# A tail that shares its sums between three engines, and half a shared unit moved ahead of the first expert tile

## The edit

Batches 1 and 5 are summed by GpSimd, batch 0 by TensorE, and five by VectorE, two of these between its shared products. The first half of batch 4's shared unit is made behind the first tile's transposes. The result rows are weighed and scattered by halves, the two parts of `add_attention` stand in successive tiles, and the opening's instructions stand in another order on VectorE, ScalarE and TensorE. The core of the diff (a rename and waits that follow from it are left out):

```diff
-ADD_AT = {NORMAL_FROM + (b + 1) * TPB: b for b in range(BATCH)}
-BIAS_AT = {j + 2: b for j, b in ADD_AT.items()}
+SCALE_AT = {NORMAL_FROM + (b + 1) * TPB: b for b in range(BATCH)}
+ADD_AT = {j + 1: b for j, b in SCALE_AT.items()}
+BIAS_AT = {j + 2: b for j, b in SCALE_AT.items()}
...
-SUMMED = {1: EARLIER + 3, 2: EARLIER + 6, 3: EARLIER + 9, 5: EARLIER + 12, 6: EARLIER + 14, 7: EARLIER + 16}
-SUMS = (0, 4)
+SUMMED = {2: EARLIER + 3, 3: EARLIER + 6, 4: EARLIER + 9, 6: EARLIER + 12, 7: EARLIER + 14}
+DOWN_FREE = {6: EARLIER + 1, 7: EARLIER + 4}
+POOL_SUMS = {1: EARLIER, 5: EARLIER + 4}
+SUMS = (0,)
...
-LOADS = (1, 2, 3, 0, 4, 5, 6, 7)
-STORES = (1, 2, 3, 0, 5, 6, 4, 7)
+LOADS = (1, 2, 3, 4, 5, 0, 6, 7)
+STORES = (2, 1, 3, 4, 6, 5, 0, 7)
...
@@ shared_banks
+            if (b, c) == (AHEAD, 0):
+                return bank[0], bank[1]
...
@@ gpsimd
             def scatter_rows(j):
-                pool.wait_ge(e_yev, j + 1)
                 for s in range(SUB):
+                    pool.wait_ge(e_yev, SUB * j + s + 1)
...
+            def add_experts(n, b):
+                pool.wait_ge(x_add, POOL_SUMS[b])
+                pool.wait_ge(y_in[b], 16)
+                for k in range(TOP):
+                    if k:
+                        pool.wait_ge(f_pool, TOP * n + k)
+                    nc.gpsimd.tensor_tensor(batch(x_all, b), batch(x_all, b), y_in_sb[b][:, k, :, :], ALU.add).then_inc(f_pool, 1)
+
+            for n, b in enumerate(POOL_SUMS):
+                add_experts(n, b)
...
@@ scalar
             a_normal(1)
-            a_out(1)
...
             gelu(0)
+            a_out(1)
...
             rows_high(0)
+            shared_gate(AHEAD, 0)
             for j in range(EXPERT_TILES):
...
-                else:
-                    weigh_rows(j - 1)
...
+            weigh_rows(EXPERT_TILES - 2)
             weigh_rows(EXPERT_TILES - 1)
...
-            for b in range(AHEAD, BATCH):
+            shared_gate(AHEAD, 1)
+            for b in range(AHEAD + 1, BATCH):
...
@@ vector
             a_stats(0)
+            a_moments(0)
             a_stats(1)
             a_shifts(0)
             a_normal(0)
+            a_moments(1)
...
+            a_stats(2)
             a_shifts(1)
             a_normal(1)
-            a_stats(2)
...
-            choose(0)
+            logits_out(0)
+            dve.wait_ge(a_stat, 3)
+            moment_sums(tiles_of(2), a_step)
+            best_values(0)
+            moment_parts(tiles_of(2), a_step, 2)
+            best_places(0)
+            variance(tiles_of(2), a_step, 2, a_var)
+            choices(0)
...
             rows_low(0)
+            shared_product(AHEAD, 0)
             for j in range(EXPERT_TILES):
...
+                if j in SCALE_AT:
+                    scale_attention(SCALE_AT[j])
                 if j in ADD_AT:
                     add_attention(ADD_AT[j])
...
-            for b in range(AHEAD, BATCH):
-                if b == BATCH - 1:
-                    add_experts(1)
+            shared_product(AHEAD, 1)
+            for b in range(AHEAD + 1, BATCH):
                 if b >= AHEAD + 2:
                     add_shared(b - 2)
+                if b == BATCH - 1:
+                    add_experts(3)
                 shared_product(b, 0)
                 shared_product(b, 1)
-            add_experts(2)
+                if b == BATCH - 2:
+                    add_experts(2)
             add_shared(BATCH - 2)
-            add_experts(3)
+            add_experts(4)
             add_shared(BATCH - 1)
-            for b in (5, 6, 7):
+            for b in (6, 7):
                 add_experts(b)
...
@@ tensor
             logits(0)
+            pe.wait_ge(w1_low, 1)
+            hidden_high(0)
+            hidden_high(1)
+            hidden_low(0)
+            hidden_low(1)
             transposes(1)
-            pe.wait_ge(w1_low, 1)
-            hidden(0)
-            hidden(1)
-            logits(1)
...
                     hidden(m + 2)
+                if m == 0:
+                    logits(1)
...
             slot_transposes(0)
+            shared_up(AHEAD, 0)
             for j in range(EXPERT_TILES - 1):
...
-            for b in range(AHEAD, BATCH):
+            shared_up(AHEAD, 1)
+            for b in range(AHEAD + 1, BATCH):
                 for c in range(CS):
                     shared_up(b, c)
-                if b > AHEAD:
-                    shared_down(b - 1)
+                shared_down(b - 1)
```

More of the change, by code:

```diff
@@ L197, in block_kernel @@
         best_at = best_at.bitcast(u32)
-        ended, begun = (e1_sb[n][:, 0:EXPERT_TILES * E] for n in (1, 2))
+        ended, since = (e1_sb[n][:, 0:EXPERT_TILES * E] for n in (1, 2))
         e2_sb = [sb(f"down{k}", [P, W_ALL]) for k in range(WEIGHT_RING)]
@@ L231, in block_kernel @@
         e_up, e_gate, e_act, e_y, e_bias, e_yev = sems("e_up", "e_gate", "e_act", "e_y", "e_bias", "e_yev")
-        f_sum, f_out, stored = sems("f_sum", "f_out", "stored")
+        f_sum, f_out, f_pool, stored = sems("f_sum", "f_out", "f_pool", "stored")
         y_in = [sem(f"y_in{b}") for b in range(BATCH)]
@@ L313, in load_weights @@
                 if j >= WEIGHT_RING:
-                    sp.wait_ge(e_yev, j - WEIGHT_RING + 1)
+                    sp.wait_ge(e_yev, SUB * (j - WEIGHT_RING + 1))
                 sp.dma_start(e1_sb[k][:, :], expert1_rows[rows, :]).then_inc(e_w1[k], 16)
@@ L347, in _ @@
                     sp.wait_ge(x_add, SUMMED[b])
+                elif b in POOL_SUMS:
+                    sp.wait_ge(f_pool, TOP * (list(POOL_SUMS).index(b) + 1))
                 else:
@@ L543, in expert_gate @@
                 act.wait_ge(e_up, m + 1)
+                if m == 0:
+                    act.wait_ge(d_act, CS * AHEAD + 1)
                 nc.scalar.activation(egate[:, m % 4, :], bank[UP_BANKS[m % 4]][:, 0:SLOTS], ACT.Gelu,
@@ L549, in weigh_rows @@
                 for n in range(SUB):
-                    last = nc.scalar.activation(ys_sb[:, j % RESULT_RING, n, :], ys_sb[:, j % RESULT_RING, n, :], ACT.Copy,
-                                                scale=xs_sb[j % ROW_RING][:, n, D + 1:D + 2])
-                last.then_inc(e_yev, 1)
+                    nc.scalar.activation(ys_sb[:, j % RESULT_RING, n, :], ys_sb[:, j % RESULT_RING, n, :], ACT.Copy,
+                                         scale=xs_sb[j % ROW_RING][:, n, D + 1:D + 2]).then_inc(e_yev, 1)
             for b in range(BATCH):
@@ L598, in _, with begun, settle, step @@
             steps = [0]
-            def step(ins):
+            def begun(ins):
                 steps[0] += 1
                 ins.then_inc(r_step, 1)
+            def settle():
                 dve.wait_ge(r_step, steps[0])
-            def moments(at, counter, n, made):
+            def step(ins):
+                begun(ins)
+                settle()
+            def moment_sums(at, counter):
                 even, odd = stats[:, at, 1], stats[:, at, 4]
@@ L609, in moments, with moment_parts @@
                 nc.vector.tensor_tensor(var_eps[:, at], stats[:, at, 2], stats[:, at, 5], ALU.add).then_inc(counter, 1)
+            def moment_parts(at, counter, n):
                 dve.wait_ge(counter, 6 * n + 3)
@@ L613, in moments, with variance @@
                 nc.vector.tensor_scalar(mean[:, at], mean[:, at], 0.5, None, ALU.mult).then_inc(counter, 1)
+            def variance(at, counter, n, made):
                 dve.wait_ge(counter, 6 * n + 6)
                 nc.vector.scalar_tensor_tensor(var_eps[:, at], diff[:, at], 0.25, var_eps[:, at], ALU.mult, ALU.add).then_inc(made, 1)
+            def moments(at, counter, n, made):
+                moment_sums(at, counter)
+                moment_parts(at, counter, n)
+                variance(at, counter, n, made)
             def a_stats(g):
@@ L622, in a_stats, with a_moments @@
                 last.then_inc(a_stat, 1)
+            def a_moments(g):
                 dve.wait_ge(a_stat, g + 1)
-                moments(at, a_step, g, a_var)
+                moments(tiles_of(g), a_step, g, a_var)
             def a_shifts(g):
@@ L672, in over_e, with logits_out, best_values, best_places @@
                     return ap.unsqueeze(1).to_broadcast([P, E, self.n])
-            def choose(g):
+            def logits_out(g):
                 q = Group(g)
                 dve.wait_ge(a_lg, ready(g))
-                step(nc.vector.tensor_tensor(q.lg.rearrange("p (t e) -> p t e", e=E), q.bank[:, 0:E * q.n].rearrange("p (t e) -> p t e", e=E),
-                                             br.unsqueeze(1).to_broadcast([P, q.n, E]), ALU.add))
+                begun(nc.vector.tensor_tensor(q.lg.rearrange("p (t e) -> p t e", e=E), q.bank[:, 0:E * q.n].rearrange("p (t e) -> p t e", e=E),
+                                              br.unsqueeze(1).to_broadcast([P, q.n, E]), ALU.add))
+            def best_values(g):
+                q = Group(g)
+                settle()
                 for t in range(q.n):
```

(42 more changed lines are left out.)

## The computation

```python
xn = _layernorm(x, axis=-1)                         # x: (8, 512, 128)
# attention: q, k, v are two-layer MLPs with gelu
scores = jnp.einsum('bid,bjd->bij', q, k) / scale
out = jnp.einsum('bij,bjd->bid', scores * tril, v)
attn = layernorm(out) * ln_w + ln_b
# feed-forward: shared unit (HS = 256) and experts (E = 12, HR = 384, top 2)
ys = _geglu(xf @ Ws1 + bs1) @ Ws2 + bs2
top_val, top_idx = jax.lax.top_k((xf @ Wr + br) / TAU, 2)
top_w = jax.nn.softmax(top_val, axis=-1)
yr = sum over the two chosen experts of top_w * (_geglu(xf @ We1[e] + be1[e]) @ We2[e] + be2[e])
x = x + attn + (ys + yr)
```

## Where the time went without the edit

| | us |
|---|---|
| time, median of 3 runs | 304.34 |
| profiled execution: its own time | 304.73 |
| its span | 302.9 |
| busy: TensorE, VectorE, ScalarE, GpSimd | 290.1, 235.8, 204.3, 168.9 |
| GpSimd's first scatter of rows starts | 19.48 |
| first expert product starts | 110.91 |
| last scatter starts; loads of the expert rows are issued from | 277.11; 279.40 |
| first shared product of the tail starts | 274.14 |
| ScalarE's last copy (0.60) starts | 297.65 |

### Profiler output for the unedited kernel

The page is one execution under the profiler, slowest core; times in us unless marked ns, Lnnn a source line. Parts: engine busy times, 40 slices in busy tenths (PEclk is TensorE's granted clock), DMA queues, the critical chain, the costliest instruction groups (busy, mean ns, idle before and its releaser), DMA issues.

```text
span 302.9 us, 6965 instructions
## 1 busy us (share of the span) xinstructions
PE 290.1 (96%) x2223; PEld 267.3 (88%) x2223; DVE 235.8 (78%) x677; ACT 204.3 (67%) x449; POOL 168.9 (56%) x170
## 2 busy tenths in 40 slices
PE   7899899999999979999999999999999999999992
PEld 7767678779999979999999999999999999998870
DVE  4988975769466749888888888888888888864692
ACT  2688668651223436999898989898989887874201
POOL 3638787777777705587555555555555555565000
PEclk9799999999999999999999999999999999999998
DMA  7915364111559630878777778777778777711896
GB/s 195 314 38 151 104 253 126 54 56 63 156 156 282 267 90 20 250 234 265 241 250 238 250 241 249 245 248 241 246 246 250 241 250 242 228 44 47 277 370 185
DMA packets 40533, 59.85 MB, mean 198 GB/s; under 512 B 5361, under 2 KB 24433, under 8 KB 40273
## 3 DMA queue, kind: packets, MB, share of 16 engines
q1 hardware_dynamic: 35696, 49.44, 52.9%
q0 software_dynamic: 4800, 9.97, 9.1%
HBM read 45.24 MB, written 15.17 MB: 199 GB/s over the span
## 4 chain that ended last, share of the span: by engine, by line
PE 52%; POOL 16%; DVE 15%; issue 9%; DMA 3%; ACT 2%; SPq 0%; POOLq 0%; DVEq 0%; ACTq 0%
POOL slot_x L384 16%; PE bank L1170 15%; PE bank L961 10%; PE bank L962 9%; PE bank L963 9%; DVE wide L885 3%; PE bank L1147 3%; PE bank L1093 2%; DVE x_all L803 2%; DVE qT_all L800 2%; DVE xT_lo L874 2%; DMA x_all<-in_x 1%; DVE xT_lo L879 1%; PE bank L1218 1%; DMA slot_x<-wide,slot 1%
## 5 line engine op out<-in xcount | busy, mean ns | idle before, releaser
L390 POOL DMA_INDIRECT result<-h_sb,wide x86 | 87.2, 1014 | 67.6 <-ACT h_sb L550 53.3
L961 PE MATMUL bank<-xT_hi 128*128 128x256 f32 x258 | 83.3, 323 | 2.3 <-DVE xT_lo L879 1.3
L1170 PE MATMUL bank<-down,wide 128*128 128x128 f32 x516 | 78.3, 275 | 0.2 <-DVE wide L885 0.2
L384 POOL DMA_INDIRECT slot_x<-wide,slot x64 | 63.1, 986 | 23.1 <-issue 18.1
L544 ACT ACTIVATE gate_sb<-bank,down 128x256 f32<-128x256 f32 x129 | 61.0, 474 | 21.7 <-PE bank L963 21.2
L963 PE MATMUL bank<-xT_hi,xT_lo 128*128 128x256 f32 x258 | 72.8, 282 | 0.0
L962 PE MATMUL bank<-xT_lo,xT_hi 128*128 128x256 f32 x258 | 72.6, 281 | 0.0
L1170 PEld LDWEIGHTS bank<-down,wide 128*128 128x128 f32 x516 | 68.2, 191 | 0.4 <-DVE wide L885 0.4
L885 DVE SCALAR_TENSOR_TENSOR wide<-bank,down,gate_sb 128x256 f32<-128x256 f32 x129 | 61.7, 479 | 6.1 <-ACT gate_sb L544 4.4
L961 PEld LDWEIGHTS bank<-xT_hi 128*128 128x128 f32 x258 | 49.2, 191 | 4.3 <-DVE xT_lo L879 4.3
L962 PEld LDWEIGHTS bank<-xT_lo,xT_hi 128*128 128x128 f32 x258 | 49.1, 190 | 0.0
(11 more groups left out here) (127 smaller groups left out, 495.0 us busy)
## 6 DMA issues: line engine op xcount, KB each, us to landing
up<-in_expert SPq DMA_DIRECT2D x43, 384.0 KB, 3.3
down<-in_expert SPq DMA_DIRECT2D x43, 259.0 KB, 3.9
wide<-slot_x SPq DMA_DIRECT2D x43, 132.0 KB
wide<-result SPq DMA_DIRECT2D x8, 512.0 KB, 8.2
out<-x_all SPq DMA_DIRECT2D x8, 256.0 KB, 3.5
slot_x<-in_pads SPq DMA_DIRECT2D x12, 132.0 KB
x_all<-in_x SPq DMA_DIRECT2D x3, 512.0 KB, 6.1
wide<-wide SPq DMA_DIRECT2D x3, 512.0 KB, 3.9
```

The source lines that it names most:

```text
L384: nc.gpsimd.indirect_dma_start(slot_x, bass.IndirectOffsetOnAxis(ap=slot[:, k, t:t + 1], axis=0), wide[k][:, t, :], None).then_inc(pushed[ ...
L390: nc.gpsimd.indirect_dma_start(result, bass.IndirectOffsetOnAxis(ap=xs_sb[j % ROW_RING][:, s, D:D + 1].bitcast(u32), axis=0), ys_sb[:, j % ...
L961: mm(dst, w_high, x_high, start=True, stop=False)
L1170: last = mm(bank[u][:, s * D:(s + 1) * D], eact[:, u, c, s * P:(s + 1) * P], e2_sb[j % WEIGHT_RING][:, W_DOWN + c * D:W_DOWN + (c + 1) * D ...
```

## On the chip

New time over old: 0.989, so faster.

The changed kernel takes 300.98 us (median of four, 300.75 to 301.36) against 304.39 us for the kernel before (303.99 to 304.73): a ratio of 0.989, with a 95% interval of 0.9872 to 0.9907. The profiled execution took 300.81 us, its span is 299.0 us.

The account below looks back on a forecast made before the run. The prediction took the kernel's end to be bound by TensorE and then by the sums that follow. From 304.34 us it took 3.8, added 0.45 and 1.0, and took 0.5: about 301.4 us, within 299.8 to 303.2.

Parts of the forecast that it names:

- Even tile steps: In the expert tiles: spreading the adds evenly brings nothing, as the tiles leave TensorE almost no wait; put at 0.
- The new division of the sums: In the tail: with half a shared unit made ahead, the end moves earlier by some 3.8 us.
- the half unit made ahead: In the tail: six products of 0.23 us, or 1.4 us, leave TensorE's work there.
- the new sums: In the tail: TensorE sums one batch fewer; 2.4 us of the 3.8 us forecast there.
- GpSimd's four adds: In the tail: they make some of VectorE's 0.68 us adds wait, charged at 1.0 us, an estimate.
- The half unit in front of the first tile: Ahead of the first expert tile: 1.4 us of products partly fill TensorE's 0.92 us idle, costing about 0.45 us.
- The reordered opening: In the opening: may bring the first scatter forward by 0.5 us, as TensorE works while it waited before.

## Afterwards

### Why the prediction was right in its time and wrong in its reasons

The forecast was 301.4 us (its terms give 301.49), within 299.8 to 303.2, and 300.98 was measured. The near hit is luck. The forecast took almost the whole gain from the tail and none from the expert tiles. The chip shows the reverse: **the cause of the gain is that the two parts of the attention's add stand in successive tiles.** This alone, done in the kernel before, took it from 304.40 to 300.64 us; undone alone in the changed kernel, it took that from 300.98 to 303.84.

*Even tile steps bring nothing, since the tiles leave TensorE almost no wait.* This is the step that failed: the term was put at 0 and measured 3.4 us. It fits the waits of the products: from 111 to 274 us 1.5 us in all, 0.9 of it in front of the first tile. But most of the waiting doesn't appear there; it stood in the row of the weight loads. The waits view of before, from 115 to 270 us, for the products and for their weight loads (who waited for whom, us in total, times, longest):

```profile
PE bank L961 <- DVE xT_lo L879: 0.3, 1, 0.3
...
PEld bank L961 <- DVE xT_lo L879: 3.1, 9, 0.5
```

Eight of the nine are spaced by four tiles, as the eight batches' adds are. VectorE was busy about 88% of the tiles (74.69 of 85 us from 115 to 200), which looked like room, but 1.37 us of adds in one tile of 3.7 us was more than that tile had. Each of these eight places made its four tiles 0.42 us longer, together 3.4 us.

The Trainium skill's page "Perfetto Trace Analysis", section "Identifying the Most-Contended Engine", says that the busy share of the products is not a good measure of how close TensorE is to its roofline, and that the busy share of the weight loads is one of the two to use instead. The trace agrees: from 115 to 200 us the products are busy 84.13 us before and 85.00 after, while the weight loads, which show about twice that change, go from 83.17 to 84.82 us.

*The new division of the sums (two batches to GpSimd, one to TensorE, five to VectorE) and half a shared unit made ahead of the first tile shorten the end by 3.8 us, less 1.0 us for collisions.* From the last tile's rows to the end it was 28.48 us before and 28.37 after: 0.1 us instead of 2.8. This step failed too. The 3.8 us held 1.4 us for the half unit made ahead and 2.4 us for the new sums, and putting only the old sums back into the changed kernel (299.55 us) parts them. With the old sums and the half unit ahead this stretch is 27.1 us (270.79 to 297.9), so the half unit, with the scatter by halves, gives the 1.4 us that were forecast; with the new sums 1.3 us of it are given back. The forecast had taken the rows as there when an engine is free for them. They were not: VectorE's program had batch 2's rows in front of its last two shared products, so it waited 2.68 us for the load, and TensorE then 2.23 us for the products. In the old order the batch whose load comes first was VectorE's own, and the wait was 0.69 us. How much of the 1.4 us between 299.55 and 300.98 is this order, and how much GpSimd's adds, stays open: no run kept the new division and gave VectorE the rows that come first.

*GpSimd's four adds cost 1.0 us by keeping VectorE waiting.* The mechanism was right and the size too small: both of VectorE's pairs that overlap them were slowed, from 1.41 to 1.65 and to 2.67 us, which is 1.5 us, and leaving the four adds out brought the kernel to 298.91 us, 2.07 us less. That a GpSimd instruction which reads SBUF and a VectorE instruction with two inputs in SBUF contend is what the Trainium skill's page "SBUF — State Buffer", section "Who interferes with whom", states; the trace agrees, with the 2.67 us pair beside GpSimd's 2.94 us.

*The half unit in front of the first tile costs 0.45 us.* From the first tile's transposes to its first product it was 1.37 us and is 1.65: 0.28 us. This step held; the charge was somewhat too high.

*The reordered opening brings 0.5 us.* The first scatter does start 0.77 us earlier in the trace of the changed kernel (18.71 against 19.48). But in the kernel before with only the add split over two tiles, whose opening is the old one, it starts at 18.60, and in the four traces with the new opening at 18.50 to 18.85. The windows view of the opening (start and end, length, busy us and counts of TensorE, its weight loads, VectorE, ScalarE and GpSimd, then TensorE's granted clock, here 0.86 and 1.00, DMA share, GB/s) has the kernel before first:

```profile
8.00:20.00 12.00, 10.78 (x56) 8.30 (x57) 10.22 (x53) 8.01 (x17) 5.25 (x5) 0.86 0.72 200
```

and the run with only the split:

```profile
8.00:20.00 12.00, 11.01 (x78) 8.49 (x76) 11.33 (x59) 8.49 (x20) 6.06 (x5) 1.00 0.73 194
```

So the profiled execution before had a slower TensorE in its opening, and the old opening without that was as early as the new one. That the reordering brings anything is not shown; it was not run alone.

Added up from the measured medians: the add split over two tiles 3.8 us (3.2 of it seen in the tiles of its trace); half unit, opening and the scatter by halves together 1.1 us (from 300.64 with only the split to 299.55 with all but the new sums); the new sums minus 1.4 us. That is 3.4 us. The forecast gain of 2.9 us came close because two misses of like size have opposite signs: the tiles gave 3.8 us that were put at nothing, and the new sums, which were to give 1.4 us (2.4 less 1.0), cost 1.4.

### What to carry to other kernels

Where TensorE is the limit, read the idle time of its weight loads beside that of its products; a small wait that returns at a fixed spacing names the work that returns at that spacing, and work on a feeding engine wants to be spread evenly over the steps, even where that engine's mean load leaves room (here 88%). Before work is moved off an engine in a tail, ask when its data land and what stands behind the wait in the same engine's order. GpSimd is no free helper for adds of SBUF tiles while VectorE adds too: here the division of the sums that gave it two batches ended 1.4 us later than the old one, in which VectorE summed these two and TensorE one more, though the order of the loads and of VectorE's sums had changed with it.

### What was not expected of the hardware

A pause of TensorE in the tail can have a price of its own. In the trace of the changed kernel with the two parts of the attention's add put back into one tile, TensorE waited 2.47 us for the last shared products, and the sixteen products that came next took 3.68 us, where the same sixteen took 1.95 to 2.05 us elsewhere. Its timeline:

```profile
287.08 1.95 PE L1181 MATMUL bank<-ws_sb,shared_act 128*128 128x128 f32 x16
291.49 3.68 PE L1181 MATMUL bank<-ws_sb,shared_act 128*128 128x128 f32 x16 [2.47 <-DVE shared_act L798]
```

and the windows view of that stretch, with a granted clock of 0.84, so partly at the lower of its two levels (1.2 instead of 2.4 GHz; from 291.4 to 295.2 us, over the sixteen products, the same view gives 0.54 to 0.56):

```profile
285.00:296.00 11.00, 8.53 (x45) 7.47 (x44) 8.84 (x12) 1.38 (x2) 4.38 (x4) 0.84 1.06 372
```

The whole change's own profiled execution, with a wait of 2.23 us at the same place, kept a granted clock of 1.00 there. In the opening before, too, a wait of 1.13 us stood ahead of a mean granted clock of 0.83 from 10 to 20 us, while the run with only the split, whose opening is the same code, shows no such wait and kept 1.00. So the same opening ran once with the loss and once without, and a comparison of two single traces can show a difference of 0.8 us in one stage that need not be the change's.
